# Another order of calls on four engines in a decoder layer with recurrent attention, cross scan and routed experts

## The chip, the cores and the metric

The kernel runs on all 8 cores of one Trainium2 chip. The metric is the device time in microseconds of the slowest core. The program is the same on each core; only the data differ.

## The reference, cut to what matters

x and ctx_1024 are (4, 512, 256), fp32. Three sublayers follow each other, each with a residual and a layer norm over the 256 channels.

```python
# 1: attention: three projections of mixed x, a scan over the 512 tokens, output projection
k, v, r = xk @ Wk.T, xv @ Wv.T, xr @ Wr.T      # xm = x*mix + shifted x*(1-mix)
out_t = (a + exp(u + k_t)*v_t) / (b + exp(u + k_t));  a, b = a*ew + exp(k_t)*v_t, b*ew + exp(k_t)
x = layernorm(x + (sigmoid(r)*out) @ Wo.T)
# 2: cross: two more scans over tokens, of x and of the context
out_t = A + exp(u + x_t)*(ctx_t*Bm + max(t - 1, 0));  A, Bm = ed*A + exp(x_t)*ctx_t, eg*Bm + exp(-x_t)
x = layernorm(x + out)
# 3: a shared MLP of 2 units and 8 experts; each token takes its best 2 by sigmoid(logits);
#    an expert's output is scaled by the mean weight over all tokens of the layer that chose it
x = layernorm(x + shared(x) + sum_e where(chosen_e, expert_e(x)*wmean_e, 0))
```

## The kernel before, in words

Every core computes sublayers 1 and 2 for all four batches (b = 0 to 3; its own batch is 0), since the means over tokens need every token's choice. Only sublayer 3 is split: a core runs the MLP units for the 256 tokens that it owns. Channels lie on the 128 partitions, in two tiles (j = 0, 1), and tokens along the free axis, so a tile is 128x512 fp32 and a recurrence is one scan instruction of VectorE. A call in the programs below is named f(b, j), or f(u) for MLP unit u (0 and 1 shared, 2 to 9 the experts).

The chain of a batch in sublayer 1: mix(b, m) (VectorE; for batch 3 scale_apart on ScalarE and mix on GpSimd), project(b, m, j) (TensorE; m = 0, 1, 2 for k, v, r), exp_k and exp_r (ScalarE), weight_scan, weighted, value_scan, denominator, numerator and quotient (VectorE), log and inverse (ScalarE, together a first reciprocal), check and estimate (GpSimd), newton (VectorE), out_project on top of residual (TensorE, into two PSUM banks), norm (VectorE), scale_and_shift (GpSimd, a power for the root), normalise (ScalarE). Sublayer 2: turn (TensorE, transposes), exp_x1, exp_minus_x1 and copy_x1 (ScalarE), growing_scan and decaying_scan (VectorE), cross_in, cross_value, cross_timed, cross_boost and cross_residual (GpSimd, for j = 1 of batches 1 to 3 mostly VectorE), cross_sum (VectorE). Then square (ScalarE), route (TensorE), copy_sums, turn_sums, keep_sums. For the own tokens own_select, own_turn, own_norm, own_scale_and_shift, own_normalise, own_back and own_copy. Each MLP unit is unit (TensorE), tanh, copy_gate and copy_up (ScalarE), gate_up_product (GpSimd, units 0 to 6; gate_hidden on VectorE for 7 to 9), hide (VectorE), unit_down (TensorE) and keep_y (ScalarE). At the end the router: router_moments, router_rstd, logits, gate_exp, sigmoid, find_best and so on to choose, in two rounds (batches 0 to 2, batch 3), then choice_sums, mean_weights, combine, expert_rows and the final norm.

Buffers of a batch are used again two batches later (PARITY = 2), projections rotate through three PSUM banks (K_BANKS = 3), and MLP units through two. Every wait is a semaphore against a constant, written in the function of the call. An engine runs its calls in the order of its list, and a call that waits holds up all that stands behind it on that engine. There is no scheduler: the four lists, one each for PE (TensorE), VectorE, ScalarE and GpSimd, are written out in the kernel, and SyncE's list of DMAs is separate. Three of the functions that the prediction's steps rest on, with the scan that many share:

```python
def log(b, j):
    p = b % PARITY
    act.wait_ge(q_done, at(b, j))
def newton(b, j):

    p = b % PARITY
    dve.wait_ge(check_done, at(b, j))
    dve.wait_ge(estimate_done, at(b, j))
def scan(dst, decay, src, p, j, n):
    return V.tensor_tensor_scan(dst[:, p, j, n:T], decay[:, j:j + 1].broadcast_to([P, T - n]),
                                src[:, p, j, n - 1:T - 1], 0.0, ALU.mult, ALU.add)
```

The lines that matter: L684 and L686 a projection's two matmuls, L704 residual, L446 exp_k, L453 exp_r, L466 log, L472 inverse, L480 normalise, L932 every scan, L947 weighted, L958 denominator, L964 numerator, L972 quotient, L980 newton, L989 to L996 norm, L1011 to L1035 the cross calls, L1042 cross_residual, L1083 hide, L302 and L355 GpSimd's powers.

## Time and profile before

| | us |
|---|---|
| median of 3 runs | 154.57 |
| lowest, highest | 154.06, 156.07 |
| the profiled execution's own time | 155.32 |
| its span, slowest core (core 1) | 153.5 |
| spans of the 8 cores | 150.7 to 153.5 |

The span is from the first to the last instruction of a core; the execution's own time is longer by what lies around it, 1.8 us. All rows are of core 1. A timeline row gives the start in us, the duration in us, the engine (PE is TensorE, DVE VectorE, ACT ScalarE, POOL GpSimd, PEld the weight loads), the line of the kernel, the instruction, output<-inputs with shapes, and in brackets how long the engine had been idle and what released it. Rows of several instructions carry their count.

### The profile page before, as it was taken

What the parts mean: (1) busy time and instruction counts of PE and PEld (TensorE: products, weight loads), DVE (VectorE), ACT (ScalarE), POOL (GpSimd) and SP (SyncE); (2) the same over time, 40 slices, a digit from 0 to 9 for tenths busy, and PEclk for the clock granted to TensorE, in tenths of its full rate; (3) what the DMA queues carried; (4) which work ended last, traced back from release to release, by engine and by line L of the source; (5) the groups of instructions that cost most, each with busy time, mean ns of one, the idle gap of its engine ahead of it and who ended that gap; (6) DMA issues with size and microseconds to landing.
All of it is one profiled execution on the core that took longest, in us unless ns stands there. A gap on an engine that the chain in (4) does not pass through costs nothing.

```text
span 153.5 us, 1793 instructions; the slowest of 8 cores (150.7 to 153.5 us)
## 1 busy us (share of the span) xinstructions
PE 122.8 (80%) x534; PEld 79.2 (52%) x534; DVE 136.5 (89%) x255; ACT 64.9 (42%) x139; POOL 94.0 (61%) x82
## 2 busy tenths in 40 slices
PE   7379999739998999739498793899995497987680
PEld 7334445225654664223246581788784265865560
DVE  0155999999999999999999999999999999999853
ACT  3101125160439722368437064772676415433700
POOL 7103306586099769999389949999998774120011
PEclk9956999995999999995879999559999959999789
DMA  4999999980000000400000004000000000000001
GB/s 82 220 262 277 276 310 334 331 302 9 0 0 0 0 0 2 137 0 2 0 0 0 4 0 137 0 2 0 4 0 0 0 0 0 4 0 0 2 0 68
DMA packets 4809, 10.61 MB, mean 69 GB/s; under 512 B 1088, under 2 KB 2368, under 8 KB 4416
## 3 DMA queue, kind: packets, MB, share of 16 engines
q1 hardware_dynamic: 4384, 10.24, 21.7%
q10 hardware_dynamic: 416, 0.27, 1.2%
q8 instruction: 4, 0.07, 0.2%
q14 instruction: 5, 0.04, 0.1%
HBM read 10.24 MB, written 0.26 MB: 68 GB/s over the span
## 4 chain that ended last, share of the span: by engine, by line
DVE 54%; PE 17%; issue 15%; POOL 5%; DMA 5%; ACT 1%; SPq 1%; POOLq 0%; DVEq 0%
PE bank L684 6%; DVE xsb L932 5%; PE bank L686 5%; DVE ekv L980 5%; DMA x<-x_turned 5%; DVE xsa L932 4%; DVE er L972 4%; DVE stats L989 3%; DVE xek L1035 3%; PE bank L808 3%; DVE ekv L964 3%; DVE sbt L932 3%; DVE sa L932 3%; PE bank L793 2%; DVE ekv L947 2%
## 5 line engine op out<-in xcount | busy, mean ns | idle before, releaser
L684 PE MATMUL bank<-x,wk 128*128 128x512 f32 x48 | 29.2, 694 | 3.5 <-DMA x<-x_turned 3.5
L686 PE MATMUL bank<-mixed,wk 128*128 128x512 f32 x48 | 27.6, 659 | 0.0
L793 PE MATMUL bank<-x_turned,gu 128*128 128x256 f32 x80 | 20.6, 405 | 0.5 <-DVE hidden L1083 0.5
L713 PE MATMUL bank<-wo,ekv 128*128 128x256 f32 x64 | 17.3, 421 | 4.6 <-DVE ekv L980 4.6
L686 PEld LDWEIGHTS bank<-mixed,wk 128*128 128x128 f32 x48 | 10.5, 219 | 14.3 <-issue 13.3
L713 PEld LDWEIGHTS bank<-wo,ekv 128*128 128x128 f32 x64 | 13.2, 213 | 8.7 <-issue 5.6
L793 PEld LDWEIGHTS bank<-x_turned,gu 128*128 128x128 f32 x80 | 15.6, 201 | 3.3 <-DVE hidden L1083 0.9
L684 PEld LDWEIGHTS bank<-x,wk 128*128 128x128 f32 x48 | 9.9, 218 | 11.8 <-issue 7.8
L289 POOL TENSOR_TENSOR er<-er,ek 128x512 f32<-128x512 f32 x8 | 11.2, 1400 | 7.5 <-ACT ek L472 7.5
L296 POOL TENSOR_TENSOR ekv<-ekv,ek 128x512 f32<-128x512 f32 x8 | 11.5, 1434 | 5.6 <-ACT ek L472 5.6
L726 PE MATMUL bank<-ident,x 128*128 128x128 f32 x32 | 7.6, 319 | 6.9 <-ACT x L480 5.3
L932 DVE TENSOR_TENSOR_SCAN sbt<-bank,ek 128x511 f32<-128x511 f32 x8 | 9.6, 1206 | 3.3 <-ACT ek L446 3.3
L453 ACT ACTIVATE er<-bank 128x512 f32<-128x512 f32 x8 | 4.8, 597 | 18.0 <-PE bank L686 17.9
L466 ACT ACTIVATE ek<-er 128x512 f32<-128x512 f32 x8 | 5.1, 633 | 17.1 <-DVE er L972 17.1
L808 PE MATMUL bank<-dn,hidden 128*128 128x256 f32 x40 | 10.9, 394 | 1.5 <-ACT er L550 0.7
L277 POOL TENSOR_TENSOR apart<-x 128x512 f32<-128x512 f32 x3 | 4.2, 1416 | 11.6 <-DMA x<-x_turned 11.6
L726 PEld LDWEIGHTS bank<-ident,x 128*128 128x128 f32 x32 | 4.3, 152 | 13.1 <-issue 8.7
L480 ACT ACTIVATE x<-bank,shift,rstd 128x256 f32<-128x256 f32 x16 | 7.7, 564 | 6.8 <-POOL shift L304 6.7
L422 POOL TENSOR_TENSOR f_rstd<-f_veps,halves 128x1 f32<-128x1 f32 x2 | 1.2, 600 | 14.1 <-DVE f_veps L1252 14.1
L932 DVE TENSOR_TENSOR_SCAN sa<-bank,ekv 128x511 f32<-128x511 f32 x8 | 9.7, 1209 | 0.0
L318 POOL TENSOR_TENSOR xenk<-xsb,ctx 128x512 f32<-128x512 f32 x5 | 7.5, 1507 | 3.5 <-DVE xsb L932 3.3
L932 DVE TENSOR_TENSOR_SCAN xsb<-bank,xenk 128x510 f32<-128x510 f32 x8 | 9.6, 1203 | 0.0
(153 smaller groups left out, 286.6 us busy)
## 6 DMA issues: line engine op xcount, KB each, us to landing
x<-x_turned SPq DMA_DIRECT2D x12, 256.0 KB, 7.6
gu<-gate_up SPq DMA_DIRECT2D x1, 2560.0 KB, 17.2
ctx<-ctx_turned SPq DMA_DIRECT2D x4, 512.0 KB, 5.8
dn<-down SPq DMA_DIRECT2D x1, 1280.0 KB, 19.7
wk<-w_kvr SPq DMA_DIRECT2D x2, 256.0 KB, 8.3
wk<-w_kvr ACTq DMA_DIRECT2D x1, 256.0 KB, 6.9
wo<-w_o SPq DMA_DIRECT2D x1, 256.0 KB, 7.7
out<-total SPq DMA_DIRECT2D x2, 128.0 KB, 1.7
```

The lines of the kernel that those rows point to most:

```text
L289: pool.tensor_tensor(er[:, p, j, :], er[:, p, j, :], ek[:, p, j, :], ALU.mult).then_inc(check_done, 1)
L296: pool.tensor_tensor(ekv[:, p, j, :], ekv[:, p, j, :], ek[:, p, j, :], ALU.mult).then_inc(estimate_done, 1)
L318: pool.tensor_tensor(xenk[:, p, j, :], xsb[:, p, j, :], ctx[:, p, j, :], ALU.mult).then_inc(pool_vb, 1)
L480: A.activation(x1[:, p, n, :], norm_tile(wo_banks[n // 2], n), ACT.Identity, bias=shift[:, p, n:n + 1], scale=rstd[:, p, n:n + 1]).then_in ...
L684: pe.matmul(bank[:, :], wk[:, m, 1, cols], x_in(b, 2), start=True, stop=False)
L686: pe.matmul(bank[:, :], wk[:, m, 0, cols], mixed[:, b % PARITY, m, :], start=False, stop=True)\
L713: last = pe.matmul(norm_tile(wo_banks[n // 2], n), ekv[:, b % PARITY, k, n * P:(n + 1) * P], wo[:, k, :], start=False, stop=k == JT - 1, s ...
L726: last = pe.transpose(turn_bank[:, n * P:(n + 1) * P], x1[:, p, n, j * P:(j + 1) * P], ident[:, :])
L793: last = pe.matmul(kvr_banks[u % 2][:, g * OWN:(g + 1) * OWN], gu[:, k, u, g, :], x2_turned[:, k, :], start=g == 0 and k == 0, stop=k == J ...
L808: last = pe.matmul(kvr_banks[2][:, t * C:(t + 1) * C], hidden[:, u % 2, t * P:(t + 1) * P], dn[:, u, :], start=t == 0 and u != 1, stop=u ! ...
L932: return V.tensor_tensor_scan(dst[:, p, j, n:T], decay[:, j:j + 1].broadcast_to([P, T - n]), src[:, p, j, n - 1:T - 1], 0.0, ALU.mult, ALU ...
L980: V.scalar_tensor_tensor(ekv[:, p, j, :], er[:, p, j, :], 2.0, ekv[:, p, j, :], ALU.subtract, ALU.mult, reverse0=True).then_inc(z_done, 1)
```

## The change

The four lists of calls stand in another order. No function, wait, buffer or instruction is changed, and SyncE's list stays. Many calls move by one to ten places. Some of it, from TensorE's list (residual(0)), ScalarE's and VectorE's:

```diff
+            residual(0)
             project(0, 0, 0)
             project(0, 1, 0)
...
             project(1, 0, 0)
             project(1, 1, 0)
-            residual(0)
...
+            log(2, 1)
             normalise(1)
+            inverse(2, 1)
...
-            exp_k(3, 1)
-            log(2, 1)
...
             newton(2, 0)
+            denominator(3, 1)
+            quotient(3, 1)
+            numerator(3, 1)
+            newton(2, 1)
+            newton(3, 0)
+            cross_in(1, 1)
+            norm(2)
             growing_scan(1, 1)
```

At the end of TensorE's list route(3) and turn_sums(3) move behind unit_down(7), while unit(8) and unit(9) move forward; on VectorE the calls of experts 6 to 9 come ahead of logits(0), and on ScalarE keep_y and tanh come ahead of gate_exp.

TensorE, from its first instruction (L823 warm-up, L704 residual, L684 and L686 a projection), the difference:

```order
@@ -1,4 +1,5 @@
 L670 UNCONDITIONAL_BRANCH
 L823 MATMUL bank<-ones 128x128 x12
+L704 MATMUL bank<-ident,x 128x128 x8
 L684 MATMUL bank<-x,wk 128x512
 L686 MATMUL bank<-mixed,wk 128x512
@@ -17,16 +18,4 @@
 L684 MATMUL bank<-x,wk 128x512
```

Residual(0)'s eight transposes now stand ahead of the first projection; before they stood behind the eighth.

ScalarE around normalise(1), before (L480 is normalise(1), the L466 ahead of it log(2,0), the one behind it log(2,1); L446 is exp_k(3,0) and (3,1), L453 exp_r(2,1), L472 inverse(2,0), L509 square(0,0)):

```order
L453 ACTIVATE er<-bank2 128x512
L446 ACTIVATE ek<-bank0 128x512
L466 ACTIVATE ek<-er 128x512
L472 ACTIVATE ek<-ek 128x512
L480 ACTIVATE x1<-bank3,shift,rstd 128x256 x2
L480 ACTIVATE x1<-bank4,shift,rstd 128x256 x2
L509 ACTIVATE xenk<-xek 128x512
L446 ACTIVATE ek<-bank2 128x512
L466 ACTIVATE ek<-er 128x512
```

and now (L466 ahead of L480 is log(2,1); log(2,0) stands further up, ahead of L504 copy_x1(0,1)):

```order
L497 ACTIVATE xenk<-bank5 128x512
L490 ACTIVATE xek<-bank5,vec 128x512
L453 ACTIVATE er<-bank1 128x512
L466 ACTIVATE ek<-er 128x512
L504 ACTIVATE x1_turned<-bank5 128x512
L453 ACTIVATE er<-bank2 128x512
L472 ACTIVATE ek<-ek 128x512
L446 ACTIVATE ek<-bank0 128x512
L466 ACTIVATE ek<-er 128x512
L480 ACTIVATE x1<-bank3,shift,rstd 128x256 x2
L480 ACTIVATE x1<-bank4,shift,rstd 128x256 x2
```

Both logs of batch 2 now come ahead of normalise(1), and log(2,0) ahead of exp_r(2,1) and exp_k(3,0).

VectorE ahead of norm(2), before (L932 is a scan, L1017 cross_value(1,1), L989 the first instructions of norm(2)):

```order
L932 SCALAR_TENSOR_TENSOR xsb<-bank6,xenk 128x510
L972 SCALAR_TENSOR_TENSOR er<-er,ek 128x512
L932 SCALAR_TENSOR_TENSOR xsb<-bank6,xenk 128x510
L958 SCALAR_TENSOR_TENSOR ek<-ek,eu,sbt 128x512
L980 SCALAR_TENSOR_TENSOR ekv<-er,ekv 128x512
L1017 TENSOR_TENSOR xenk<-xsb,ctx 128x512
L972 SCALAR_TENSOR_TENSOR er<-er,ek 128x512
L932 SCALAR_TENSOR_TENSOR sa<-bank6,ekv 128x511
L989 BN_STATS stats<-bank3 128x6 x2
```

and now (L1011 is cross_in(1,1)):

```order
L932 SCALAR_TENSOR_TENSOR xsb<-bank6,xenk 128x510
L932 SCALAR_TENSOR_TENSOR sbt<-bank6,ek 128x511
L932 SCALAR_TENSOR_TENSOR sa<-bank6,ekv 128x511
L980 SCALAR_TENSOR_TENSOR ekv<-er,ekv 128x512
L958 SCALAR_TENSOR_TENSOR ek<-ek,eu,sbt 128x512
L972 SCALAR_TENSOR_TENSOR er<-er,ek 128x512
L964 SCALAR_TENSOR_TENSOR ekv<-ekv,eu,sa 128x512
L980 SCALAR_TENSOR_TENSOR ekv<-er,ekv 128x512 x2
L1011 TENSOR_TENSOR xekv<-xek,ctx 128x512
L989 BN_STATS stats<-bank3 128x6 x2
```

Three scans (growing_scan(1,0), weight_scan(3,1), value_scan(3,1)) now stand together, and seven calls on tensors in SBUF stand behind them without a scan between; the second growing_scan of batch 1 moved behind norm(2).

## Rows read from the trace of the kernel before

**Rows 1.** Page: busy us, share of the span, instructions by engine.
```profile
PE 122.8 (80%) x534; PEld 79.2 (52%) x534; DVE 136.5 (89%) x255; ACT 64.9 (42%) x139; POOL 94.0 (61%) x82
```

**Rows 2.** Timeline of VectorE, single moments: start us, us, engine, line, what.
```profile
13.29 1.22 DVE L932 TENSOR_TENSOR_SCAN sbt<-bank,ek 128x511 f32<-128x511 f32 x1 [3.35 <-ACT ek L446]
...
29.91 0.68 DVE L947 TENSOR_TENSOR ekv<-bank,ek 128x512 f32<-128x512 f32 x1
...
43.42 0.16 DVE L996 TENSOR_SCALAR veps<-mv 128x4 f32<-128x4 f32 x1
...
64.63 0.16 DVE L996 TENSOR_SCALAR veps<-mv 128x4 f32<-128x4 f32 x1
...
91.96 0.17 DVE L996 TENSOR_SCALAR veps<-mv 128x4 f32<-128x4 f32 x1
...
106.48 0.16 DVE L996 TENSOR_SCALAR veps<-mv 128x4 f32<-128x4 f32 x1
...
128.95 0.68 DVE L1042 TENSOR_TENSOR xek<-x_turned,xek 128x512 f32<-128x512 f32 x1
...
142.41 0.17 DVE L1211 TENSOR_SCALAR count<-bank 128x8 f32<-128x8 f32 x1 [0.37 <-PE bank L817]
```

**Rows 3.** Timeline of VectorE and GpSimd, 83.2 to 89.0 us.
```profile
83.24 0.72 DVE L958 SCALAR_TENSOR_TENSOR ek<-ek,eu,sbt 128x512 f32<-128x512 f32 x1
...
83.89 1.75 DVE L980 SCALAR_TENSOR_TENSOR ekv<-er,ekv 128x512 f32<-128x512 f32 x1
...
85.05 1.71 POOL L296 TENSOR_TENSOR ekv<-ekv,ek 128x512 f32<-128x512 f32 x1
...
85.56 1.75 DVE L1017 TENSOR_TENSOR xenk<-xsb,ctx 128x512 f32<-128x512 f32 x1
...
86.72 1.72 POOL L331 TENSOR_TENSOR xek<-xek,xenk 128x512 f32<-128x512 f32 x1
...
87.24 1.76 DVE L972 SCALAR_TENSOR_TENSOR er<-er,ek 128x512 f32<-128x512 f32 x1
...
88.92 1.21 DVE L932 TENSOR_TENSOR_SCAN sa<-bank,ekv 128x511 f32<-128x511 f32 x1
```

**Rows 4.** Groups of VectorE by form: count, busy us, mean ns, idle before.
```profile
L980 DVE SCALAR_TENSOR_TENSOR ekv<-er,ekv 128x512 f32<-128x512 f32 x8 | 9.0, 1130 | 0.0
...
L972 DVE SCALAR_TENSOR_TENSOR er<-er,ek 128x512 f32<-128x512 f32 x8 | 8.8, 1106 | 0.0
...
L1035 DVE SCALAR_TENSOR_TENSOR xek<-xsa,xeu_inv,xek 128x512 f32<-128x512 f32 x8 | 8.1, 1016 | 0.1
...
L958 DVE SCALAR_TENSOR_TENSOR ek<-ek,eu,sbt 128x512 f32<-128x512 f32 x8 | 8.0, 998 | 0.0
```

**Rows 5.** Timeline of TensorE, first projections and residual(0), residual(3).
```profile
8.80 2.04 PE L684 MATMUL bank<-x,wk 128*128 128x512 f32 x2 [3.48 <-DMA x<-x_turned]
...
12.34 1.91 PE L684 MATMUL bank<-x,wk 128*128 128x512 f32 x2
...
14.05 1.09 PE L686 MATMUL bank<-mixed,wk 128*128 128x512 f32 x2
...
25.28 1.04 PE L704 MATMUL bank<-ident,x 128*128 128x128 f32 x8
...
96.33 1.92 PE L704 MATMUL bank<-ident,x 128*128 128x128 f32 x8
```

**Rows 6.** Timeline of ScalarE (normalise(1)) and VectorE (quotient(2,1)).
```profile
66.64 1.93 ACT L480 ACTIVATE x<-bank,shift,rstd 128x256 f32<-128x256 f32 x4 [2.98 <-POOL shift L304]
...
67.74 1.15 DVE L972 SCALAR_TENSOR_TENSOR er<-er,ek 128x512 f32<-128x512 f32 x1
```

**Rows 7.** Timeline of GpSimd, the router's first power.
```profile
125.72 2.73 POOL L355 TENSOR_TENSOR r_rstd<-r_var,halves 128x12 f32<-128x12 f32 x1 [1.09 <-DVE r_var L1105]
```

**Rows 8.** Timeline of GpSimd and VectorE around scale_and_shift(0).
```profile
44.67 1.49 POOL L302 TENSOR_TENSOR rstd<-veps,halves 128x4 f32<-128x4 f32 x1
...
45.18 0.74 DVE L964 SCALAR_TENSOR_TENSOR ekv<-ekv,eu,sa 128x512 f32<-128x512 f32 x1
```

More of the change, by code:

```diff
@@ L597, in _ @@
[L597 to L608 removed]
+            inverse(2, 1)
+            exp_minus_x1(1, 0)
+            exp_x1(1, 0)
+            exp_k(3, 1)
+            copy_x1(1, 0)
+            exp_r(3, 0)
+            log(3, 0)
@@ L1338, in _ @@
             norm(1)
-            numerator(2, 1)
-            weight_scan(3, 0)
-            cross_sum(0, 0)
-            weighted(3, 0)
-            quotient(2, 1)
-            value_scan(3, 0)
-            cross_sum(0, 1)
-            own_select()
+            weighted(3, 0)
+            weight_scan(2, 1)
+            center_gate()
+            denominator(2, 1)
+            cross_sum(0, 0)
+            quotient(2, 1)
+            weight_scan(3, 0)
+            cross_sum(0, 1)
+            denominator(3, 0)
```

357 lines of the change are left out of this document (171 added, 186 removed).

## The prediction

> **What bounds the kernel now.** I read the page's busy times first, then the instructions of VectorE in order of time, the groups of VectorE with their mean durations, and last the places where the moved calls stand on the other engines. VectorE is busy 136.5 of 153.5 us [rows 1]. Its largest gaps are at the start, before the first weight scan [rows 2], and at the end, before the last statistics; four of the costliest groups of VectorE show at most 0.1 us of idle time before them [rows 4]. So the order decides the time only through three things: when VectorE can start, how long its instructions take, and what it waits for in the last stage.
>
> The durations are not fixed. VectorE's instructions with two tensors in SBUF come in two lengths: 0.72 us alone and 1.75 us when GpSimd runs a 512-column instruction at the same time [rows 3]. The group shows both engines in lockstep: VectorE starts one at 83.89, 85.56 and 87.24, GpSimd at 85.05 and 86.72. One instruction of each passes per 1.68 us. A scan next to them keeps its 1.21 us, and so does a multiply that reads a PSUM bank. I price a scan at 1.13 us from start to start, a free two-tensor instruction at 0.63, a PSUM multiply at 0.60, and a two-tensor instruction that meets GpSimd at up to 1.68, so 1.05 more. In the groups of VectorE [rows 4] the surplus over the free length is (1.130-0.68)x8 = 3.6 us for newton, (1.106-0.68)x8 = 3.4 for quotient, (1.016-0.72)x8 = 2.4 for cross_sum and (0.998-0.72)x8 = 2.2 for denominator: 11.6 us in four of the forms. An order pays less of it when a scan stands between two such calls, and more when they stand in a row while GpSimd has work.
>
> **The change part by part.** Nothing is added or removed, so I walk VectorE's new program and carry the other three engines beside it: each call starts when its engine is free and what it waits for is done, at the prices above. ScalarE gets 0.50 to 0.55 us a tile, GpSimd 1.22, a projection at full TensorE clock 1.72 (from the first of its two pairs to the next projection's). I compare at six calls whose time before is known [rows 2], and correct for work that one order has done by then and the other has not.
>
> *Start.* TensorE now runs residual(0), eight transposes, before the first projection. It waits for the same tile of x, so it can't use the gap. The first projection and half of the second ran at half clock: a pair of matmuls shows 2.04 and 1.91 us at 8.80 and 12.34, and 1.09 from 14.05 on [rows 5]. Eight transposes take 1.04 us at full clock and 1.92 at half, some 1.7 to the next start [rows 5]. If the clock rises at about the same moment as before, the transposes and all but the end of the first projection run at half clock, and it ends near 13.95 and not 12.34. VectorE's first scan moves from 13.29 to 14.9: **+1.6 us**. Bounds: 0, if VectorE then waits for the second batch of x anyway, and 1.9, the half-clock row.
>
> *To weighted(1,0).* Five two-tensor calls meet GpSimd, mix(1,2) the first, at 18. I get its end at 31.8, against 30.5 before and 0.7 for mix(2,2), which the new order has done: late by 0.6. The stage gives back **1.0**, since the late start lets GpSimd finish x_apart(2) beside a PSUM multiply.
>
> *To norm(0).* Both newton(0,*) now stand behind both denominators of batch 1, so the output projection starts at 39.7 and norm(0), which waits for it, ends at 44.6, against 43.5 before: late by 1.15, **+0.55**. Bounds: 0, and 1.7 if that projection runs at half clock.
>
> *To norm(1).* I get 64.0 against 64.7, but weight_scan(2,1), denominator(2,1) and center_gate, 2.1 us, are still undone: late by 1.4, **+0.25**.
>
> *To norm(2).* Here the largest term falls. Work at free prices: 6 scans 6.8, two PSUM multiplies 1.2, norm and own_norm 3.15, own_select 1.0, center_gate 0.35, 15 two-tensor calls 9.5, together 22.0. Two waits: log(2,0) now stands ahead of exp_k(3,0) on ScalarE, and so weighted(3,0) waits 0.8; log(2,1) stands ahead of normalise(1), which before ran at 66.64, before quotient(2,1) had ended at 68.89 [rows 6]. It now starts at 71.6, exp_r(3,0) ends at 76.5 and quotient(3,0) waits 1.1. And in the second half newton(2,0), denominator(3,1), quotient(3,1), numerator(3,1), newton(2,1), newton(3,0) and cross_in(1,1) stand in a row with no scan, while GpSimd has five checks, estimates and cross steps to do: five of the seven pay 1.05, as do two around cross_sum(0,0), 7.5 in all. 22.0 + 1.9 + 7.5 = 31.4, and 64.0 + 31.4 = 95.4, against 92.1 before. The different work evens out to 0.1, so the kernel is late by 3.2: **+1.8**. Bounds: -0.5, if the waits are covered and two fewer collide; +5, if every second of the 15 collides and the waits double.
>
> *To norm(3).* growing_scan(1,1), decaying_scan(1,0) and the hides stand between the two-tensor calls. I get 106.9 against 106.6, with 2.6 us undone (two cross_sums, a copy, growing_scan(2,1)) and 0.3 done early: late by 2.6, **-0.6**.
>
> *To the last cross_residual.* I get 133.3 against 129.6; four calls on experts (1.3 us) are done early, the first router steps (0.8) are not: late by 3.2, **+0.6**.
>
> *Tail.* Before, VectorE's router steps were interleaved with the hides of experts 6 to 9, and it then waited 0.37 for the last unit_down [rows 2]. Now the experts are through early and both rounds of the router stand last. Work: 8.2 us of router steps as before, 0.45 for logits(0), 1.0 for three expert calls, 0.8 for sums and moments; waits: 1.3 for route(3), which stands behind unit_down(7), 0.3 for GpSimd's power, 2.73 long [rows 7], whose cover is now three short calls, and 0.2 for ScalarE. 10.5 + 1.8 = 12.3 us against 12.9: mean_weights starts at 145.6 against 142.41: **+0.1**. Cheaper is possible by 1.3, dearer by 2.7, the whole power. From there to the end nothing changes its place.
>
> Sum: 1.6 - 1.0 + 0.55 + 0.25 + 1.8 - 0.6 + 0.6 + 0.1 = 3.3 us. On the profiled execution that is 155.3 + 3.3 = 158.6 us. That execution lay 0.75 over the median of the runs shown, so the median goes from 154.6 to **157.9 us**, 2.1% slower.
>
> There is an exception to the collisions. GpSimd's power on 4 columns ran from 44.67 for 1.49 us, and numerator(1,1) started inside it at 45.18 and took its free 0.74 [rows 8]. So I charge nothing for a two-tensor call beside a power. The Trainium skill (SBUF — State Buffer, "Who interferes with whom") says that a VectorE instruction with two SBUF inputs contends with any GpSimd instruction that reads SBUF. By that rule the power, too, would hold VectorE back, and the new order, with numerator(1,1) and denominator(2,1) beside one, would lose about 1.2 us more, an estimate from the power's length, 159.1; the row speaks against it, the sum goes by the row, and I give the rule no chance beyond the forecast's own range.
>
> **The rivals.**
> *The collisions fall out well (level).* Whether two engines meet depends on some tenths of a microsecond, and a stall on one moves the next meeting. If three of the seven collisions before norm(2) fall away (3.2 us), the kernel ends at 154.7. For it: both programs hold the same calls, and before also had runs of three. Against it: in the row of seven GpSimd has its operands early and isn't short of work.
> *Faster, because VectorE stalls less everywhere.* The place is the port that both engines use. 11.6 us of surplus stand in four groups. If the new order sheds four tenths of that (4.5) against before, and the start (1.6) and half of the 1.9 of waits are covered, the forecast's 3.3 goes to 3.3-4.5-1.6-0.9 = -3.7: 150.9. It decides from about three collisions fewer than I count (3.3/1.05); all of it needs four, the start and the waits. For it: denominators and quotients are paired, with GpSimd waiting for an inverse meanwhile. Against it: my count of collisions in the new order comes to about as many as before.
> *Slower still, through the heads of queues.* log(2,0), log(2,1) and log(3,1) on ScalarE wait for quotients and hold up exp, normalise and copies that VectorE and TensorE need. I priced two such waits at 1.9. If VectorE reaches the quotients 2 us later than in my walk, it loses them a second time at each (two times 1.9), since nothing else in its queue can pass: 157.9 + 3.8 = 161.7.
> *The change does nothing*, as VectorE has no idle time to lose: 154.6. It is part of the first rival.
>
> **How the numbers follow.** The forecast has a chance of 0.50, its own range 156.2 to 160.2. Level has 0.20, faster 0.13, the heads of queues 0.17. Two per cent is about what a measurement here can tell from no change: 151.5 and 157.7. The forecast lies just above the upper one: I put 0.31 of it above and 0.19 below. Faster by over 2%: 0.11 of the 0.13. Slower: 0.31 + 0.17 = 0.48. Within: 0.41. The range leaves out about a tenth on either side: 152.6 to 162.0.
>
> **What would show it.** Right: first scan on VectorE 0.5 to 1.9 us later; normalise(1) starting after 70 us, just behind a log; VectorE idle near quotient(3,0); a row of 1.7 us instructions before norm(2); VectorE's busy time about as before, with more idle. Wrong: norm(2) ending before 93 us, or VectorE's busy time down by over 4 us, which would say that the surplus was shed; or a tail in which VectorE is done with the router well before 142 us.

## The result and the profile after

The new order takes 164.55 us (median of 4 runs, 163.09 to 165.16) against 155.22 for the kernel before beside it: a ratio of 1.0585, 95% interval 1.0528 to 1.0642. Forecast were 157.9 us and a range up to 162.0: the sign was right, the size not. About 9 us were lost where I had 3.3. Ratios are of executions in the faster of two states; in the slower one the cores of a die show a lower clock than the others.

The page after, busy us, share of the span and instructions by engine:

```profile
PE 123.0 (76%) x534; PEld 80.7 (50%) x534; DVE 138.1 (85%) x255; ACT 65.0 (40%) x139; POOL 91.0 (56%) x82
```

Against [rows 1], VectorE's busy time is up by only 1.6 us, but the span grew by 9.0, from 153.5 to 162.5. VectorE's instructions hardly got dearer in sum; it stands still for 7.4 us more (162.5-138.1 against 153.5-136.5). The forecast's largest term was about dear instructions. The timeline of VectorE after (core 4, the slowest) shows where it stands:

```profile
14.67 1.22 DVE L932 TENSOR_TENSOR_SCAN sbt<-bank,ek 128x511 f32<-128x511 f32 x1 [6.28 <-ACT ek L446]
...
31.39 0.68 DVE L947 TENSOR_TENSOR ekv<-bank,ek 128x512 f32<-128x512 f32 x1
...
44.68 1.62 DVE L989 BATCH_NORM_STATS2 stats<-bank 128x6 f32<-128x256 f32 x4 [1.78 <-PE bank L713]
...
46.83 0.16 DVE L996 TENSOR_SCALAR veps<-mv 128x4 f32<-128x4 f32 x1
...
65.23 0.16 DVE L996 TENSOR_SCALAR veps<-mv 128x4 f32<-128x4 f32 x1
...
78.68 0.73 DVE L972 SCALAR_TENSOR_TENSOR er<-er,ek 128x512 f32<-128x512 f32 x1 [1.04 <-ACT er L453]
...
97.67 0.16 DVE L996 TENSOR_SCALAR veps<-mv 128x4 f32<-128x4 f32 x1
...
108.95 0.16 DVE L996 TENSOR_SCALAR veps<-mv 128x4 f32<-128x4 f32 x1
...
135.33 1.28 DVE L1042 TENSOR_TENSOR xek<-x_turned,xek 128x512 f32<-128x512 f32 x2
...
138.62 0.42 DVE L1083 SCALAR_TENSOR_TENSOR hidden<-gated,bank 128x256 f32<-128x256 f32 x1 [0.87 <-PE bank L808]
...
140.67 0.20 DVE L1094 COPY r_sums<-bank 128x40 f32<-128x40 f32 x1 [1.62 <-PE bank L749]
...
151.50 0.17 DVE L1211 TENSOR_SCALAR count<-bank 128x8 f32<-128x8 f32 x1 [0.29 <-PE bank L817]
...
158.28 0.43 DVE L1246 BATCH_NORM_STATS2 f_stats<-bank 128x6 f32<-128x256 f32 x1 [1.48 <-PE bank L835]
```

These are the moments of [rows 2]. The L996 rows are norm(0) to norm(3), L1042 the last cross_residual, L1211 mean_weights. Against the moments that the prediction's walk gives, in its order:

| moment, us | first scan | weighted(1,0) | norm(0) | norm(1) | norm(2) | norm(3) | last cross_residual | mean_weights |
|---|---|---|---|---|---|---|---|---|
| forecast | 14.9 | 31.8 | 44.6 | 64.0 | 95.4 | 106.9 | 133.3 | 145.6 |
| measured | 14.67 | 32.07 | 46.99 | 65.39 | 97.83 | 109.11 | 136.61 | 151.50 |

Two errors stand out: 2.4 us by norm(0), and 2.6 between the last cross_residual and mean_weights. What lies between adds up to 0.9, because its errors cancel in part: from norm to norm, and on to the last cross_residual, they are -1.0, +1.0, -0.2 and +1.1. Behind mean_weights there is none on this core: the last stage took 8.93 us, and 8.96 on the slowest core of the kernel before. So mean_weights, 151.50 for 142.41, is late by the whole loss.

TensorE after, at the start (L704 residual(0)), at the first output projection (L713) and at the end. A matmul in fp32 leaves two records here, a transpose one, so L835's x8 are four matmuls:

```profile
9.49 1.94 PE L704 MATMUL bank<-ident,x 128*128 128x128 f32 x8 [3.16 <-DMA x<-x_turned]
11.22 1.86 PE L684 MATMUL bank<-x,wk 128*128 128x512 f32 x2
12.91 1.02 PE L686 MATMUL bank<-mixed,wk 128*128 128x512 f32 x2
...
40.13 5.38 PE L713 MATMUL bank<-wo,ekv 128*128 128x256 f32 x16 [2.59 <-DVE ekv L980]
...
133.10 3.78 PE L793 MATMUL bank<-x_turned,gu 128*128 128x256 f32 x8 [1.45 <-DVE hidden L1083]
136.68 1.91 PE L808 MATMUL bank<-dn,hidden 128*128 128x256 f32 x4
...
150.86 0.61 PE L817 MATMUL bank<-chosen_sums,ones 128*128 128x16 f32 x2 [2.56 <-DVE chosen_sums L1198]
152.90 3.62 PE L835 MATMUL bank<-ek,mixed 128*128 128x256 f32 x8 [1.43 <-ACT mixed L668]
156.35 1.89 PE L835 MATMUL bank<-er,mixed 128*128 128x256 f32 x8
```

Eight records of L835 take 1.89 us at 2.4 GHz and 3.62 at 1.2 GHz. The half-clock rows stand behind waits of TensorE (3.16, 2.59, 1.45, 2.56 and 1.43 us in these rows). Ahead of its last choice_sums it waits 2.56 us now, where before it waited 0.69 us ahead of the last unit_down and not again until the 1.43. Such a wait doesn't bring the clock down on every core. On core 7 L793 stands behind the same wait at full clock:

```profile
130.58 1.99 PE L793 MATMUL bank<-x_turned,gu 128*128 128x256 f32 x8 [1.44 <-DVE hidden L1083]
```

That is 1.99 us where core 4 shows 3.78, and it decides how long VectorE waits in the tail, as is told below.

ScalarE and GpSimd at the places of [rows 6] and [rows 7]:

```profile
72.92 0.63 ACT L466 ACTIVATE ek<-er 128x512 f32<-128x512 f32 x1 [7.33 <-DVE er L972]
73.45 1.92 ACT L480 ACTIVATE x<-bank,shift,rstd 128x256 f32<-128x256 f32 x4
```
```profile
137.07 2.28 POOL L355 TENSOR_TENSOR r_rstd<-r_var,halves 128x12 f32<-128x12 f32 x1 [7.60 <-DVE r_var L1105]
```

normalise(1) stands behind log(2,1) and starts at 73.45, where the forecast had 71.6 and before 66.64. The row of seven ahead of norm(2) came as forecast; five of them are long (the first L980 and one of the two in the x2 row are not):

```profile
85.82 1.01 DVE L980 SCALAR_TENSOR_TENSOR ekv<-er,ekv 128x512 f32<-128x512 f32 x1
86.76 1.75 DVE L958 SCALAR_TENSOR_TENSOR ek<-ek,eu,sbt 128x512 f32<-128x512 f32 x1
88.54 1.64 DVE L972 SCALAR_TENSOR_TENSOR er<-er,ek 128x512 f32<-128x512 f32 x1
90.11 1.76 DVE L964 SCALAR_TENSOR_TENSOR ekv<-ekv,eu,sa 128x512 f32<-128x512 f32 x1
91.78 2.35 DVE L980 SCALAR_TENSOR_TENSOR ekv<-er,ekv 128x512 f32<-128x512 f32 x2
94.06 1.75 DVE L1011 TENSOR_TENSOR xekv<-xek,ctx 128x512 f32<-128x512 f32 x1
```

### The profile page after: what moved, and what is told of

It is laid out like the page before. It is cut to its first block, busy times and chain, and to the rows that moved or that the text cites. A ratio compares the mean times of both kernels' runs of the same rounds, so it can differ in the third digit from the quotient of the medians.

```text
span 162.5 us, 1793 instructions; the slowest of 8 cores (157.2 to 162.5 us)
## 1 busy us (share of the span) xinstructions
PE 123.0 (76%) x534; PEld 80.7 (50%) x534; DVE 138.1 (85%) x255; ACT 65.0 (40%) x139; POOL 91.0 (56%) x82
## 4 chain that ended last, share of the span: by engine, by line
DVE 54%; issue 18%; PE 13%; ACT 6%; DMA 5%; POOL 2%; SPq 0%; POOLq 0%; DVEq 0%; ACTq 0%
DMA x<-x_turned 5%; DVE sbt L932 5%; DVE er L972 4%; DVE xsb L932 4%; DVE xsa L932 3%; PE bank L713 3%; DVE ekv L964 3%; DVE ekv L980 3%; DVE sa L932 3%; DVE ek L958 3%; DVE ekv L947 3%; DVE xekv L1011 2%; PE bank L793 2%; DVE mixed L928 2%; DVE hidden L1083 2%
## 5 line engine op out<-in xcount | busy, mean ns | idle before, releaser
L684 PE MATMUL bank<-x,wk 128*128 128x512 f32 x48 | 26.6, 638 | 3.4 <-ACT er L453 2.8
L686 PE MATMUL bank<-mixed,wk 128*128 128x512 f32 x48 | 24.7, 596 | 0.0
L793 PE MATMUL bank<-x_turned,gu 128*128 128x256 f32 x80 | 21.0, 416 | 1.4 <-DVE hidden L1083 1.4
L793 PEld LDWEIGHTS bank<-x_turned,gu 128*128 128x128 f32 x80 | 16.4, 211 | 4.4 <-DVE hidden L1083 1.8
L713 PE MATMUL bank<-wo,ekv 128*128 128x256 f32 x64 | 16.3, 412 | 2.6 <-DVE ekv L980 2.6
L466 ACT ACTIVATE ek<-er 128x512 f32<-128x512 f32 x8 | 5.0, 628 | 28.6 <-DVE er L972 28.6
L713 PEld LDWEIGHTS bank<-wo,ekv 128*128 128x128 f32 x64 | 13.1, 209 | 6.0 <-issue 3.9
L686 PEld LDWEIGHTS bank<-mixed,wk 128*128 128x128 f32 x48 | 9.6, 199 | 12.6 <-issue 12.3
L684 PEld LDWEIGHTS bank<-x,wk 128*128 128x128 f32 x48 | 9.1, 203 | 13.2 <-issue 7.2
L932 DVE TENSOR_TENSOR_SCAN sbt<-bank,ek 128x511 f32<-128x511 f32 x8 | 9.6, 1205 | 6.3 <-ACT ek L446 6.3
L808 PEld LDWEIGHTS bank<-dn,hidden 128*128 128x128 f32 x40 | 7.7, 204 | 8.0 <-ACT er L550 3.8
L958 DVE SCALAR_TENSOR_TENSOR ek<-ek,eu,sbt 128x512 f32<-128x512 f32 x8 | 11.0, 1382 | 0.1
L480 ACT ACTIVATE x<-bank,shift,rstd 128x256 f32<-128x256 f32 x16 | 7.7, 565 | 7.1 <-POOL shift L304 7.1
L338 POOL TENSOR_TENSOR xek<-xek,x_turned 128x512 f32<-128x512 f32 x6 | 8.7, 1450 | 2.6 <-DVE xek L1028 2.5
L972 DVE SCALAR_TENSOR_TENSOR er<-er,ek 128x512 f32<-128x512 f32 x8 | 9.2, 1154 | 1.1 <-ACT er L453 1.0
## 6 DMA issues: line engine op xcount, KB each, us to landing
gu<-gate_up SPq DMA_DIRECT2D x1, 2560.0 KB, 18.4
```

Of the source, the lines that this page charges most:

```text
L338: pool.tensor_tensor(xek[:, p, j, :], xek[:, p, j, :], x1_turned[:, p, j, :], ALU.add).then_inc(pool_s, 1)
L684: pe.matmul(bank[:, :], wk[:, m, 1, cols], x_in(b, 2), start=True, stop=False)
L686: pe.matmul(bank[:, :], wk[:, m, 0, cols], mixed[:, b % PARITY, m, :], start=False, stop=True)\
L713: last = pe.matmul(norm_tile(wo_banks[n // 2], n), ekv[:, b % PARITY, k, n * P:(n + 1) * P], wo[:, k, :], start=False, stop=k == JT - 1, s ...
L793: last = pe.matmul(kvr_banks[u % 2][:, g * OWN:(g + 1) * OWN], gu[:, k, u, g, :], x2_turned[:, k, :], start=g == 0 and k == 0, stop=k == J ...
L808: last = pe.matmul(kvr_banks[2][:, t * C:(t + 1) * C], hidden[:, u % 2, t * P:(t + 1) * P], dn[:, u, :], start=t == 0 and u != 1, stop=u ! ...
```

## The experiments

Each ratio is against the kernel before on the same chip. "Stage" is a time on VectorE between two of the moments above, as the median of the eight cores of the profiled execution; the last stage runs from mean_weights to VectorE's last instruction. expert_rows is TensorE's last call, 16 records of L835.

### Where the loss is: the two orders put together

Six kernels run one order up to a point and the other behind it, on all four engines. Calls that one order has done by then are not done again, so every kernel computes the same. At the seam of the first, on GpSimd, against the new order:

```diff
-            scale_and_shift(0)
...
+            scale_and_shift(0)
...
-            cross_timed(0, 0)
...
+            cross_timed(0, 0)
```

New up to norm(0), then old:

> All four engines follow the new order up to norm(0) and the old one from there. Stage theory: the lateness that the new order has at norm(0), 3.5 us, is carried to the end, so 155.2 + 3.5 = 158.7 us. Rival (a late start is given back, since VectorE is the bound and later stages have slack on the other engines): under 156.5 us.

Measured 155.51 us, 1.0023 [0.9987, 1.0058]. By the time the rival was right. By the traces it was luck in part: the slowest core reached mean_weights at 143.76 us, 1.35 later than the slowest core of the kernel before, and made it up in the last stage, 7.36 us for 8.96. There all eight cores ran expert_rows at full clock, where before three did not. before_filled, told below, is the kernel before with full clock on all eight cores, and ran at 0.9936; against that a late start and a late norm(0) cost 0.9 per cent, about 1.4 us.

New up to norm(2), then old:

> New order up to norm(2), old order from there. Stage theory: lateness 5.6 us at norm(2), so 160.8 us. Rival (the stretch before norm(2) only moved work, and what it lost comes back behind it): the same as the kernel with the new order up to norm(0), about 158.7, or less.

Measured 158.43 us, 1.0222 [1.0156, 1.0288], as the rival. Here, too, all eight cores ran expert_rows at full clock.

New up to norm(3), then old:

> New order up to norm(3), old order from there. The kernels with the new order up to norm(0) and norm(2) lost 0.4 and 3.4 us. Theory C (the remaining 6 us are lost behind norm(3), in the last batch, the experts and the router): 158 to 159.5 us. Rival D (they are lost between norm(2) and norm(3), where ScalarE's normalise(3), tanh and the copies of the MLP units change places): 162 to 164.5 us.

Measured 160.43 us, 1.0319 [1.0265, 1.0372], between the two theories. Of the step from 1.0222 the stages show only 0.6 us on VectorE (norm(2) to norm(3) 11.3 for 13.7, then 26.0 for 23.0). The last stage went from 7.4 to 8.9 us, with the same calls in it.

New up to the last cross_residual, then old:

> New order up to the last cross_residual, old order in the tail. Theory A: 164.5 - 2.5 = 162 us. Rival B: the experts are already through when the tail begins, nothing is left to stand between the router's steps, and it stays at 164 to 165 us.

Measured 166.26 us, 1.0712 [1.0653, 1.0771]: worse than the new order throughout. Both theories missed. The old tail wants the router's root when it has only just been asked for; VectorE's first router step reads

```profile
139.09 0.26 DVE L1111 TENSOR_TENSOR score<-r_sums,r_rstd 128x96 f32<-128x96 f32 x1 [2.39 <-POOL r_rstd L355]
```

Old up to the last cross_residual, then new:

> Old order up to the last cross_residual, new order only in the tail; little differs there, since the old order has left the experts 6 to 9 to both. Theory A (the tail's loss of 2.6 us is a matter of the order of the tail itself: route(3) behind the experts, the router's steps without other work between them): 155.2 + 2 to 3.5 = 157.2 to 158.7 us. Rival B (the tail was late only because of how many calls stood before it in the new order): 155 to 156 us.

Measured 163.52 us, 1.0531 [1.0468, 1.0595], dearer than both theories. At this seam VectorE has the calls of experts 7 to 9 ahead of the ready first round of the router, and these wait for TensorE. That is read from the order of its calls alone; no trace shows it, so the cause is not shown.

Old up to norm(2), then new:

> Old order up to norm(2), new order from there: the converse of the cut at norm(2). If the parts add up, it loses what that cut left, 9.3 - 3.4 = 5.9 us: 161.1 us (ratio 1.038). If the new order behind norm(2) is only slow because its first part leaves it a bad state (ScalarE's queue, the clock): under 158 us.

Measured 162.87 us, 1.0502 [1.0438, 1.0567], dearer than the 1.038 that adding up gave. All that is behind norm(2) costs 7.8 us on top of the old first part, where the full order less after_to_norm2 gives 1.0585-1.0222 of 155.4, 5.6. The parts do not add up exactly: why is not shown. By both, more than half of the loss lies behind norm(2).

### Ahead of norm(2): queue heads and the row of seven

logs_behind puts the logs back behind the calls that they held up, on ScalarE:

```diff
-            log(2, 0)
             copy_x1(0, 1)
             exp_r(2, 1)
-            inverse(2, 0)
             exp_k(3, 0)
-            log(2, 1)
+            log(2, 0)
+            inverse(2, 0)
             normalise(1)
+            log(2, 1)
             inverse(2, 1)
```

> The new order with ScalarE's log(2,0) and inverse(2,0) put back behind exp_k(3,0), and log(2,1) back behind normalise(1), as they stood before; nothing else. The full new order ran at 1.0585 of the kernel before, and the stage from norm(0) to norm(2) carries about 3 us of that. Theory L (the heads of ScalarE's queue cost what the forecast gave them: normalise(1) at 73.5 instead of 66.6, quotient(3,0) waiting 1.0 us): 1.5 to 2.5 us come back, 1.043 to 1.050, and the stage norm(1) to norm(2), 32.5 us on the median core, falls to 30.0 to 31.0. Rival M (they cost nothing, since VectorE would be busy anyway and later stalls move in): 1.055 to 1.062, and the stage stays at 32.0 or above. Against both: dearer than 1.065, if inverse(2,0) comes too late for newton(2,0).

Measured 163.54 us, 1.0531 [1.0482, 1.058]. VectorE's waits between norm(1) and norm(2), 1.3 us on the median core, are gone; the stage falls from 32.5 to 31.8 only, and holds nine long two-tensor instructions for eight. Neither theory's whole: half of the wait came back as a meeting with GpSimd.

row_apart puts scans into the row of seven, on VectorE:

```diff
             growing_scan(1, 0)
-            weight_scan(3, 1)
-            value_scan(3, 1)
             newton(2, 0)
+            weight_scan(3, 1)
             denominator(3, 1)
+            value_scan(3, 1)
             quotient(3, 1)
+            growing_scan(1, 1)
             numerator(3, 1)
...
             norm(2)
-            growing_scan(1, 1)
```

> The new order with VectorE's row of seven two-tensor calls ahead of norm(2) broken up: weight_scan(3,1), value_scan(3,1) and growing_scan(1,1) stand between newton(2,0), denominator(3,1), quotient(3,1) and numerator(3,1) instead of ahead of them and behind norm(2). Work up to the end of the stage grows by one scan of 1.2 us, which then is missing behind it. Theory P (the row pays the long length because no scan stands in it; five of the seven ran at 1.64 to 1.76 us): two to four of them fall to 0.75, 2 to 4 us come back less what GpSimd's delay costs, 1.035 to 1.048. Rival Q (GpSimd has the same work to do and meets VectorE elsewhere): within 1 us of the new order, 1.052 to 1.065.

Measured 163.85 us, 1.0538 [1.0505, 1.0571], as Q. The stage has seven long instructions on the median core for eight, and stays at 32.4 us with one scan more in it; the next one falls from 11.3 to 10.9.

norm2_mended has both edits, with the old order behind norm(2):

> The new order up to norm(2) and the old one behind it, as in after_to_norm2 (158.43 us, 1.0222 [1.0156, 1.0288]), with both edits of logs_behind and row_apart. Theory T (VectorE's 1.3 us of waits and its eight long instructions between norm(1) and norm(2) are two separate costs, each of which brought 0.5 per cent at most alone because the other stayed): 1.005 to 1.014. Rival U (a wait that goes comes back as a meeting with GpSimd: logs_behind had no idle time left in the stage but nine long instructions for eight): 1.016 to 1.024, with idle time and long instructions together unchanged to 0.5 us.

Measured 158.56 us, 1.0209 [1.0158, 1.026], against 1.0222 without the edits. It looked like U. But from norm(1) to norm(3) it took 45.3 us on the median core for 46.1, and 44.8 if two cores whose granted clock was 0.80 and 0.81 are left out, and the end had not come earlier: on the slowest core norm(0) was 1.3 later (47.21 for 45.94), and four of eight cores ran expert_rows at half clock and a fifth in 4.6 us, where in after_to_norm2 all ran it in 3.9. On its slowest core:

```profile
145.98 0.29 PE L817 MATMUL bank<-chosen_sums,ones 128*128 128x16 f32 x2
147.71 3.57 PE L835 MATMUL bank<-ek,mixed 128*128 128x256 f32 x8 [1.43 <-ACT mixed L668]
```

TensorE enters the gap of 1.43 us at full clock and leaves it at half. What became of this is told with the clock below.

### Behind norm(3): the router

router_early moves the router's first round up between the last experts on VectorE, and gate_exp(0) ahead of copy_sums(3) on ScalarE:

```diff
+            router_moments(0)
             gate_hidden(8)
...
-            router_moments(0)
-            hide(8)
-            gate_hidden(9)
-            hide(9)
-            keep_sums(3)
             logits(0)
-            router_moments(1)
+            hide(8)
             sigmoid(0)
+            gate_hidden(9)
...
```

> The new order, but router_moments(0) right behind keep_sums(2), logits(0) behind the last cross_residual, and the steps of the router's first round between the calls of experts 8 and 9 and keep_sums(3), as in the old order; gate_exp(0) ahead of copy_sums(3). VectorE waited 0.87 us for hide(8) and 1.62 for keep_sums(3) with the router's first round ready but queued behind. Theory E (the tail is VectorE's own queue): 2.0 to 3.5 us off 164.5, so 161 to 162.5. Rival F (the tail is paced by TensorE at half clock and by unit_down): at most 0.8 off.

Measured 163.07 us, 1.0471 [1.0402, 1.0541], some 1.8 us better than the new order, just short of E. From the last cross_residual to mean_weights VectorE needs 12.0 us for 14.3; the stage ahead is 0.5 longer and the last one 0.4. The waits of 0.87 and 1.62 are gone: on the median core VectorE waits 0.5 us in this stage for 2.2, and these 1.7 us are nearly the whole gain. The ready steps of the router fill what were waits for TensorE. That other calls stand between the steps adds little by itself. Such small steps depend on each other, and one starts 0.22 to 0.29 us after the one ahead although an unrelated one starts after 0.11, as L1179 here behind L1176:

```profile
149.32 0.19 DVE L1176 TENSOR_TENSOR others_score<-others_score,order 128x32 f32<-128x32 f32 x1
149.43 0.17 DVE L1179 RECIPROCAL weight_sum<-weight_sum 128x4 f32<-128x4 f32 x1
```

VectorE before, where a hide stands in the chain:

```profile
132.11 0.26 DVE L1157 TENSOR_TENSOR first<-first,place 128x96 f32<-128x96 f32 x1
132.29 0.42 DVE L1083 SCALAR_TENSOR_TENSOR hidden<-gated,pair 128x256 f32<-128x256 f32 x1
132.62 0.25 DVE L1163 SCALAR_TENSOR_TENSOR others_score<-first,score 128x96 f32<-128x96 f32 x1
```

and after, where the chain stands by itself:

```profile
143.29 0.26 DVE L1153 TENSOR_TENSOR first<-first,order 128x96 f32<-128x96 f32 x1
143.58 0.25 DVE L1155 TENSOR_REDUCE place<-first 128x12 f32<-128x96 f32 x1
143.87 0.26 DVE L1157 TENSOR_TENSOR first<-first,place 128x96 f32<-128x96 f32 x1
```

A hide of 0.33 us from start to start adds only 0.51-0.29 = 0.22 when it stands in the chain, so seven expert calls there save at most 0.8 us.

### TensorE's clock at the end

clock_end adds matmuls of ones by ones into a bank that nobody reads, in the new order:

```diff
+            for _ in range(6):
+                pe.matmul(turn_bank[:, 0:P], ones[:, :], ones[:, :], start=True, stop=True)
             choice_sums(1)
+            for _ in range(6):
+                pe.matmul(turn_bank[:, 0:P], ones[:, :], ones[:, :], start=True, stop=True)
             expert_rows()
```

> The new order with 6 matmuls of ones into the free turn bank ahead of choice_sums(1) and 6 ahead of expert_rows, to keep TensorE active in its two last waits; the results don't change. On most cores of the kernel before, mean_weights to the last instruction took 7.4 us, in the new order 9.0 to 9.5, with the last 8 expert matmuls' first pairs at half clock. Theory G (the clock costs these 1.5 to 2 us): 162.5 to 163.2 us. Rival H (the diagonal matrices from ScalarE pace it): 164 to 165 us.

Measured 162.55 us, 1.0443 [1.0379, 1.0506], 2.2 us better, as G. On cores 4 to 7 expert_rows took 3.8 us, and the last stage 7.8 to 8.2 for 8.9 to 9.4, though expert_rows begins about 1 us later there, behind the added matmuls. That is about half of the 2.2. It changes two things at once, the clock and the moment of choice_sums(1), so it doesn't price the clock alone, and the other half is not placed.

early_and_awake, with the edits of router_early and clock_end:

> The new order with both changes that alone brought it from 1.0585 to 1.0471 (the router's first round moved up between experts 8 and 9) and to 1.0443 (six idle matmuls for TensorE ahead of choice_sums(1) and six ahead of expert_rows, so that its granted clock doesn't fall to half before the last matmuls). Theory H (two separate costs, VectorE's router steps with nothing beside them and TensorE's clock after its idle time): they add up, 1.030 to 1.036, 160.0 to 161.0 us. Rival I (one cost seen twice: with the router early TensorE waits less, so its clock is up anyway): no better than the better of the two, 1.043 to 1.047.

Measured 161.78 us, 1.0399 [1.0357, 1.0442]: between H and I. A part of the two is the same.

all_mended, with the four edits:

> The new order with the edits of logs_behind, row_apart, router_early and clock_end together. early_and_awake ran at 1.0399; the two edits ahead of norm(2) brought 0.005 each alone. If all four add: 1.028 to 1.034, 159.5 to 160.7 us. If the two ahead of norm(2) are one and the same: 1.034 to 1.040. Either way it stays slower than the kernel before, since the rest of the moves between norm(1) and the last cross_residual is not undone.

Measured 160.38 us, 1.0329 [1.0261, 1.0398]: at the seam of the two expectations. Four edits take back 2.6 of 5.9 per cent. All eight cores now run expert_rows at full clock and need 7.4 us for the last stage, so the 3.3 per cent that remain lie ahead of it.

before_awake, the kernel before with the twelve matmuls:

> The kernel before with the twelve idle matmuls of clock_end, six ahead of choice_sums(1) and six ahead of expert_rows. In the slowest core of before the eight matmuls of expert_rows start at 143.81 with 3.65 us for the first eight records, half clock, and mean_weights to the end takes 9.0 us, 7.4 on the median core. Theory V (the fall of the clock costs the kernel before as well, on the core that ends last): 0.988 to 0.996, faster than both kernels. Rival W (the clock on the cores that end last is set elsewhere, or the added matmuls come between unit_down(9) and the sums and delay them by what they save): 0.998 to 1.004.

Measured 155.84 us, 1.003 [1.0004, 1.0056], Rival W's second reason. All eight cores now run expert_rows at full clock, and still it isn't faster: the six matmuls ahead of choice_sums(1) hold up mean_weights, which waited 0.37 us before:

```profile
144.79 0.17 DVE L1215 TENSOR_SCALAR count<-bank 128x8 f32<-128x8 f32 x1 [1.70 <-PE bank L817]
```

before_filled keeps only the second six, in the gap:

```diff
             choice_sums(1)
+            for _ in range(6):
+                pe.matmul(turn_bank[:, 0:P], ones[:, :], ones[:, :], start=True, stop=True)
             expert_rows()
```

> The kernel before with six idle matmuls only between choice_sums(1) and expert_rows, where TensorE waits 1.43 us for mixed anyway; none ahead of choice_sums(1), where before_awake let VectorE wait 1.70 us for the sums instead of 0.37. In the profile of before the sixteen records of expert_rows take 5.6 us on three of eight cores, which then need 9.0 us from mean_weights to the end, and 3.8 to 3.9 on the other five, which need 7.4. Theory V2 (the clock can be held over that gap for nothing): all eight cores show 3.8 to 4.2 and 7.3 to 7.6, and the kernel gains what its slowest core loses now, 0.988 to 0.996. Rival W2 (a core whose clock is down before the gap isn't brought up by 1.5 us of matmuls, or the core that ends last isn't one of the three): 0.997 to 1.003.

Measured 154.62 us, 0.9936 [0.9909, 0.9964], faster than both kernels. On TensorE (L917 are the added matmuls):

```profile
142.92 0.29 PE L817 MATMUL bank<-chosen_sums,ones 128*128 128x16 f32 x2
143.06 1.58 PE L917 MATMUL bank<-ones 128*128 128x128 f32 x12
144.64 1.97 PE L835 MATMUL bank<-ek,mixed 128*128 128x256 f32 x8
```

norm2_filled, the same six in norm2_mended:

> norm2_mended (1.0209) with the same six matmuls. There the stages from norm(1) to norm(3) had become 1.5 us shorter than in after_to_norm2 (46.2 to 44.7 on the median core), but five of eight cores ran expert_rows in 4.6 to 6.0 us instead of 3.9. Theory X (the gain ahead of norm(3) is real and was hidden by TensorE's clock at the end): 1.006 to 1.014, with expert_rows at 3.8 to 4.2 on all cores. Rival Y (the later norm(0), 0.6 us, and the chance lie of the cores made up the rest; the order up to norm(2) costs 2 per cent whatever the clock at the end): 1.016 to 1.024.

Measured 157.68 us, 1.0131 [1.0079, 1.0183], as X: the edits ahead of norm(2) do gain, and the clock had hidden it. (The 1.5 and 0.6 us in this expectation are the 0.8 and 1.3 of above; 1.5 was the difference of sums of two medians.) The gain over norm2_mended, 0.8 per cent, is small and the intervals overlap; what speaks for the cause is the clock on each core, and that from norm(1) to norm(3) the median core takes 44.4 us where after_to_norm2, at full clock in expert_rows as well, takes 46.1. Against before_filled, which has the same six matmuls, the order up to norm(2) with both edits still costs 1.0131-0.9936, 2.0 per cent, which is also what Y says.

after_filled, the same six in the new order:

> The new order with six idle matmuls only between choice_sums(1) and expert_rows, as in before_filled (0.9936) and norm2_filled (1.0131 against 1.0209 without them). In the profile of the new order expert_rows takes 5.5 to 6.2 us on all eight cores and mean_weights to the end 9.4 on the median core; with these matmuls the other two orders showed 3.9 and 7.4. Theory Z (the clock at the end is a term of its own, about 2.0 us on every core): 1.043 to 1.049. Rival Z2 (here TensorE has waited 2.56 us ahead of choice_sums(1) and comes to the gap at half clock already, so that six matmuls don't bring it up): expert_rows stays at 4.6 us or above on most cores and the ratio at 1.052 to 1.060.

Measured 165.04 us beside a kernel before of 157.04, 1.0488 [1.0411, 1.0564]. The ratio leaves Z and Z2 open (1.0488 is at Z's upper end); the trace speaks for Z2, as expert_rows stays at 4.7 us or above on all cores. TensorE on core 5:

```profile
149.39 0.61 PE L817 MATMUL bank<-chosen_sums,ones 128*128 128x16 f32 x2 [2.57 <-DVE chosen_sums L1200]
149.84 2.91 PE L917 MATMUL bank<-ones 128*128 128x128 f32 x12
152.54 3.49 PE L835 MATMUL bank<-ek,mixed 128*128 128x256 f32 x8
```

Here TensorE is at half clock before the gap (L817 takes 0.61, not 0.29), the added matmuls run at half clock themselves, and expert_rows begins later and no faster. The records of expert_rows, summed, and the last stage, over the cores:

| | expert_rows, us | last stage, us |
|---|---|---|
| before | 3.8 to 3.9 on five cores, 5.6 on three | 7.3 to 7.4, 9.0 |
| after | 5.5 to 6.2 on eight | 8.9 to 9.6 |
| after_to_norm0, after_to_norm2 | 3.9 on eight | 7.3 to 7.4 |
| after_to_norm3 | 3.8 to 3.9 on three, 5.5 to 5.6 on five | 7.3 to 7.4, 8.9 to 9.0 |
| norm2_mended | 3.8 to 3.9 on three, 4.6 on one, 5.3 to 6.0 on four | 7.4, 8.0, 8.7 to 9.4 |
| before_filled, norm2_filled, all_mended | 3.8 to 3.9 on eight | 7.3 to 7.4 |
| after_filled | 4.7 to 5.7 on eight | 9.2 to 10.2 |

### The start

before_warm has 22 matmuls of ones for 12 ahead of the first projection (WARM_UP):

> The kernel before, with 22 instead of 12 matmuls of ones by ones at TensorE's start, in the 3.5 us in which it waits for x. Before, the first two projections show pairs of 2.04, 1.91 and 1.91 us at half clock and 1.09 from 14.05 us on. Theory S (the start bounds VectorE, and so the end): the first projections run at full clock, the first scan comes at 11.5 to 12.3 instead of 13.3, and the kernel gains 1 to 1.7 us, 0.989 to 0.994. Rival R (a start that is earlier or later is given back before norm(1), as after_to_norm0 suggests, which started late and ended level): 0.997 to 1.003. If the added matmuls run at half clock and end behind the arrival of x, 1.000 to 1.005.

Measured 155.78 us, 0.9996 [0.9959, 1.0033], as R. The first pair of the first projection takes 1.10 us, not 2.04, and VectorE's first scan comes at 11.33, not 13.29. It is given back at once:

```profile
11.33 1.22 DVE L932 TENSOR_TENSOR_SCAN sbt<-bank,ek 128x511 f32<-128x511 f32 x1 [2.25 <-ACT ek L446]
14.78 0.75 DVE L928 SCALAR_TENSOR_TENSOR mixed<-apart,vec,x 128x512 f32<-128x512 f32 x1 [2.23 <-POOL apart L277]
```

The next mix waits for GpSimd's x_apart, which waits for x. It stood there at 14.42 before.

## Why the prediction missed

The composed kernels price the parts. A difference of two ratios is taken from 155.4 us; each is uncertain by about 1 us. The last column is how much later mean_weights starts on the slowest core of each profiled execution (142.41, 143.76, 146.49, 147.17, 151.50), and leaves out what TensorE's clock does in the last stage; it is uncertain by about 1 us as well, since the cores start at different times.

| part | forecast, us | by ratios, us | at mean_weights, us |
|---|---|---|---|
| to norm(0) | +1.15 | +0.4 | +1.4 |
| norm(0) to norm(2) | +2.05 | +3.1 | +2.7 |
| norm(2) to norm(3) | -0.6 | +1.5 | +0.7 |
| behind norm(3) | +0.7 | +4.1 | +4.3 |

By either column the forecast misses most behind norm(3).

*Start, +1.6; to weighted(1,0), -1.0.* The mechanism was there: residual(0) took 1.94 us at half clock, and the first scan came at 14.67 for 14.9. before_warm shows that a first scan 2 us earlier gains nothing, as the second input comes no earlier.

*To norm(0), +0.55.* I priced the output projection at full clock and named 1.7 as the bound for half clock. It ran at half clock for the most part (granted 0.53 and 0.60 up to 44 us, 5.38 us in all; 3.69 on core 7, at full clock), and norm(0) waited 1.78 us. The bound was the case on the slowest core. Of a norm(0) that is 3.4 us later there than before (46.99 for 43.58), work done early gives back 2.8 by norm(1) (18.4 us for 21.2). So at mean_weights the head costs about what I forecast, 1.4 for 1.15; that the ratio shows only 0.4 fits the clock in the last stage.

*To norm(1), +0.25.* It took 18.4 us for a forecast 19.4.

*To norm(2), +1.8.* The mechanism was right and the size a little small: normalise(1) behind log(2,1), the wait of 1.04 us for a forecast 1.1, five of the row of seven long. The stage took 32.4 us for 31.4, with waits of 1.3 for 1.9 and eight long instructions for seven (which at 1.05 are 7.35, not 7.5). Undoing the queue heads and the row gave about 0.5 per cent each alone. Between 1.0222 and norm2_filled's 1.0131, both at full clock in expert_rows, there are 1.4 us. The rest, 1.3 per cent against the kernel before and 2.0 against before_filled, is not traced to single calls.

*To norm(3), -0.6.* VectorE's own part behind after_to_norm3's seam was +0.6. The other 1.5 on its median core stand in the last stage: TensorE ran expert_rows at half clock on five cores for none. No step of mine joined the two.

*To the last cross_residual, +0.6.* Forecast 26.4 us, measured 27.5 on every core. VectorE waits 0.6 of it; the rest is not traced.

*Tail, +0.1: this is the step that failed.* Forecast 12.3 us, measured 14.9 on core 4 and 14.3 on the median core. Its largest term, "8.2 us of router steps as before", was too small. VectorE works from 140.67 to 151.21 us, 10.5 us in a row. Of these logits(0), keep_sums and router_moments(1) take 1.0, which I had priced apart; the router steps take 9.5. They did so before, too: there they stand between 129.55 and 142.04 us, and without keep_sums, router_moments(1) and seven expert calls, 2.9 us from start to start, 9.6 are left. So 8.2 was a misreading of the kernel before, and not a cost of the new order. What the new order costs here is waits: the stage grew from 12.8 to 14.9 us, and VectorE's waits in it from 0.37 to 2.8.

The second term was the waits. I gave them 1.8 us and put them at route(3), at the power and at ScalarE. The power's wait didn't come, since it ran at 137.07 while VectorE waited for others; the waits on core 4 were 0.87 for unit_down, 1.62 for route(3) and 0.29, 2.8 together. On cores 6 and 7 there were 1.07 and 0.29 only, 1.4 together, and the stage took 13.5: there TensorE ran the L793 ahead of unit_down at full clock, 1.99 us for 3.78. So 1.3 of the miss of 2.6 on core 4 is the router steps, 1.0 the waits, which TensorE's half clock had lengthened by 1.4, and 0.3 the expert calls. No term of the tail had that clock.

*"From there to the end nothing changes its place", 0.* That was true of the calls. On the median core the stage took 9.4 us for 7.4, since the last matmuls stand behind TensorE's waits that the order had just moved, and I took their clock to stay as it was. On the slowest cores it took 8.93 for 8.96, as the slowest core of the kernel before ran them at half clock as well. That the 0 came out there is luck.

*The power beside two-tensor calls, nothing charged.* This held. GpSimd's power of norm(0) ran from 47.07 for 1.47 us, and numerator(1,1) started inside it and took its free length:

```profile
47.07 1.47 POOL L302 TENSOR_TENSOR rstd<-veps,halves 128x4 f32<-128x4 f32 x1 [0.86 <-DVE veps L996]
```
```profile
48.16 0.74 DVE L964 SCALAR_TENSOR_TENSOR ekv<-ekv,eu,sa 128x512 f32<-128x512 f32 x1
```

Only 0.4 us of the two overlap there. In the kernel before a power of 1.39 us covers the whole of one such call, and in the new order a power beside scans alone takes 1.02:

```profile
92.21 1.39 POOL L302 TENSOR_TENSOR rstd<-veps,halves 128x4 f32<-128x4 f32 x1 [2.08 <-DVE veps L996]
92.64 0.69 DVE L1022 TENSOR_TENSOR xenk<-xenk,tm 128x512 f32<-128x512 f32 x1
...
97.91 1.02 POOL L302 TENSOR_TENSOR rstd<-veps,halves 128x4 f32<-128x4 f32 x1 [2.65 <-DVE veps L996]
```

So VectorE keeps its length, and it is the power on 4 columns that is longer beside two-tensor calls, 1.39 to 1.49 us for 1.02. The rule of the Trainium skill (SBUF — State Buffer, "Who interferes with whom"), by which a VectorE instruction with two SBUF inputs contends with a GpSimd instruction that reads SBUF, agrees with the traces in that the two meet. The forecast had applied it with VectorE as the one that pays; in the traces it is the power.

Of the rivals, heads of queues (161.7) came nearest in time, by a cause that was not the main one: logs_behind, which removes two of the three, gave 0.5 per cent. The other two fall with the sign. VectorE's busy time rose by 1.6 us, so the forecast's sentence that my count of collisions is about as many as before held.

What stays open: how the 1.3 per cent ahead of norm(2) and the 3.3 per cent of all_mended divide further, and why the same last calls met full clock on eight cores in after_to_norm2 and half clock on four in norm2_mended, and, more widely, why one core leaves the same wait at full clock and another at half. Where in the program the clock falls is known for one execution of each kernel only.

## What to carry to other kernels

When an order is changed, ask of each place where TensorE is made to wait what clock it has afterwards: its next matmuls are part of the moved call's price. Two kernels that seem level may differ in that clock alone, so compare it core by core before calling a step free. An earlier start gains nothing if the next input comes no earlier. Near the end of a program put steps that are ready ahead of calls that must wait for another engine; nothing behind them can fill the wait. And take the price of a chain of small steps from the starts in its rows, less what the calls between them add.

## What the runs showed of the hardware

- TensorE enters the gap of 1.43 us ahead of expert_rows at full clock on all eight cores of the kernel before (L817 in 0.29 us). On three of them it leaves it at half clock (3.60 to 3.65 us for eight records), on five at full (1.97). Six matmuls of ones in that gap kept it up on all cores in two orders. Where it was at half clock ahead of the gap (L817 in 0.61), the same six took 2.91 us and did not bring it up in time (3.49).
- Six filler matmuls in the gap cost nothing here (0.9936). Six ahead of a result that VectorE waits for did: 1.70 us of wait for 0.37.
- A step of VectorE on 32 or 96 columns that needs the result of the one ahead starts 0.22 or 0.29 us after it; one that doesn't starts 0.11 us after one on 32 columns (149.32 to 149.43).
- Behind the same wait of 1.44 to 1.45 us eight records of L793 took 3.78 us on core 4 and 1.99 on core 7 of one execution.
- A GpSimd power on 4 columns took 1.39 to 1.49 us beside VectorE calls with two SBUF inputs, which kept their 0.69 to 0.74, and 1.02 beside scans.
